# A recurrent-attention and gated-FFN layer on eight cores: a new order of the steps on all engines

## What was changed

Only the table ORDER changes; every step does the same work on the same operands. On TensorE spread.0 moves ahead of ffn.0, k.0 behind q.0, the four v steps are taken apart by ffn.5 to ffn.7, q.2 and k.2 move behind kt.0 and score.0, kv.2 behind score.2, and lin.0 from behind most.2 to a place ahead of most.0 and y.3. On SyncE all the q weights (w.6, w.1, w.0, 1 MB in all) are issued ahead of the first FFN piece (load.0). Part of the scaling changes hands between ScalarE and VectorE (scale.1, scale.11, scale.103, scale.105 and scale.107 to ScalarE, scale.5 and scale.13 to VectorE), and the step qdec.0 goes from GpSimd to VectorE. VectorE runs cast.0 to cast.9 and act.2 to act.10 in long rows, later than before.

```diff
@@ -70,42 +70,42 @@
 
 ORDER = {
     "pe": """
-        warm.0 warm.1 xt.0 xt.1 warm.2 xt.2 qa.0 xt.3 ffn.0 k.0 spread.0 ffn.1 q.0 ffn.2 q.1 spread.1 ffn.3 q.2
-        spread.2 ffn.4 k.1 ffn.5 v.0 v.1 v.2 v.3 ffn.6 kt.0 k.2 score.0 ffn.7 kv.0 kt.1 ffn.8 kv.1 score.1 ffn.9
-        y.0 ffn.10 k.3 kt.2 ffn.11 kv.2 score.2 ffn.12 y.1 ffn.13 q.3 kt.3 ffn.14 score.3 y.2 ffn.15 kv.3 most.0
-        y.3 most.1 rest.0 rest.1 most.2 lin.0 lin.1 lin.2 lin.3 rest.2 most.3 rest.3
+        warm.0 warm.1 xt.0 xt.1 warm.2 xt.2 xt.3 qa.0 spread.0 ffn.0 q.0 ffn.1 k.0 ffn.2 spread.1 q.1 spread.2
+        ffn.3 k.1 ffn.4 v.0 v.1 ffn.5 v.2 ffn.6 v.3 ffn.7 kt.0 q.2 ffn.8 kv.0 score.0 k.2 kt.1 ffn.9 kv.1
+        score.1 ffn.10 y.0 ffn.11 k.3 kt.2 ffn.12 score.2 kv.2 ffn.13 y.1 ffn.14 q.3 kt.3 ffn.15 kv.3 score.3
+        y.2 lin.0 most.0 y.3 most.1 rest.0 rest.1 most.2 lin.1 lin.2 lin.3 rest.2 most.3 rest.3
     """,
     "act": """
-        angle.0 angle.1 turn.0 angle.2 angle.3 turn.1 xh.0 xf.0 xf.1 xh.1 xf.2 xh.2 x8.0 x8.1 x8.2 x8.3 xf.3
-        abs.0 table.0 up.0 abs.1 gate.0 xh.3 scale.2 table.1 w_high.1 up.1 gate.1 scale.4 w_high.2 w_high.3 up.2
-        gate.2 scale.3 gelu.0 gelu.1 gelu.2 gate.3 up.3 gelu.3 scale.5 w_high.5 w_high.6 w_high.7 w_high.8
-        w_high.10 up.4 gate.4 gelu.4 scale.6 turn.2 turn.3 up.5 gate.5 vtok.0 gelu.5 abs.2 table.2 vtok.1 abs.3
-        table.3 vtok.2 vtok.3 up.6 k_tok.0 gate.6 gelu.6 up.7 gate.7 gelu.7 k_tok.1 gate.8 gelu.8 up.8 scale.100
-        gate.9 scale.13 up.9 gelu.9 yv.0 up.10 gate.10 gelu.10 scale.14 k_tok.2 gate.11 gelu.11 up.11 gate.12
-        gelu.12 up.12 scale.104 yv.1 gate.13 gelu.13 up.13 k_tok.3 gate.14 gelu.14 up.14 yv.2 up.15 gate.15
-        gelu.15 yv.3 ffnev.0 tanh.0 ffnev.1 tanh.1 ffnev.2 tanh.2 ffnev.3 tanh.3
+        angle.0 angle.1 angle.2 turn.0 turn.1 xh.0 xf.0 xf.1 xh.1 turn.2 x8.0 x8.1 x8.2 x8.3 xh.2 xh.3 xf.2 xf.3
+        scale.1 angle.3 gate.0 up.0 scale.2 abs.0 table.0 gate.1 up.1 turn.3 gelu.0 gate.2 gelu.1 scale.3 up.2
+        gelu.2 scale.4 up.3 gate.3 w_high.9 w_high.10 w_high.11 scale.6 gelu.3 up.4 gate.4 gelu.4 vtok.0 vtok.1
+        up.5 abs.1 gate.5 gelu.5 table.1 gate.6 up.6 vtok.2 gelu.6 vtok.3 abs.2 up.7 scale.11 gate.7 abs.3
+        k_tok.0 table.2 table.3 w_high.7 gate.8 up.8 gelu.7 gelu.8 k_tok.1 scale.100 gate.9 gelu.9 up.9 up.10
+        gate.10 scale.14 gelu.10 yv.0 up.11 gate.11 gelu.11 scale.103 k_tok.2 gate.12 up.12 scale.104 gelu.12
+        scale.105 gate.13 gelu.13 up.13 scale.107 yv.1 up.14 gate.14 gelu.14 k_tok.3 gate.15 gelu.15 up.15 yv.2
+        ffnev.0 tanh.0 yv.3 ffnev.1 tanh.1 ffnev.2 tanh.2 ffnev.3 tanh.3
     """,
     "dve": """
-        bn.0 aggr.0 bn.1 aggr.1 norm.0 bn.2 aggr.2 norm.1 reduce.0 norm.2 bn.3 aggr.3 scale.0 round.0 norm.3
-        clamp.0 xl.0 reduce.1 clamp.1 xl.1 xl.2 top.0 top.1 scale.1 pair.0 diag.0 round.1 rotk.0 w_scale.0
-        w_scale.1 w_scale.2 w_scale.3 round.2 top.2 w_low.1 xl.3 rotq.0 w_low.2 top.3 pair.1 diag.1 round.3
-        round.4 rotq.1 w_scale.4 w_scale.5 top.4 top.5 pair.2 diag.2 w_scale.6 w_scale.7 round.5 w_scale.8
-        w_scale.9 w_scale.10 w_low.5 w_scale.11 old_back.0 w_high.9 w_low.8 w_low.9 w_high.11 w_low.10 w_low.11
-        rotk.1 reduce.2 reduce.3 clamp.2 v_dec.0 w_low.3 scale.7 round.6 round.7 scale.9 clamp.3 w_low.6 w_low.7
-        v_dec.1 rotq.2 v_dec.2 scale.8 round.8 round.9 scale.10 round.10 mul.0 cast.0 act.0 mul.1 mul.2 cast.1
-        cast.2 rotk.2 act.1 act.2 mul.3 st.0 scale.11 state.0 round.11 cast.3 act.3 mul.4 mul.5 cast.4 act.4
-        cast.5 act.5 scale.12 round.12 mul.6 cast.6 act.6 state.1 mul.7 mul.8 cast.7 cast.8 act.7 act.8
-        scale.101 round.13 st.1 mul.9 cast.9 scale.102 mul.10 cast.10 round.14 rotk.3 act.9 act.10 scale.15
-        state.2 round.15 mul.11 cast.11 act.11 round.100 round.101 round.102 scale.103 round.103 mul.12
-        scale.105 round.104 round.105 cast.12 act.12 st.2 mul.13 scale.107 rotq.3 scale.106 round.106 round.107
-        qdec.2 cast.13 act.13 mul.14 cast.14 act.14 st.3 state.3 qdec.3 mul.15 cast.15 act.15 gated.0 out.0
-        gated.1 out.1 gated.2 out.2 gated.3 out.3
+        bn.0 aggr.0 bn.1 aggr.1 norm.0 bn.2 norm.1 aggr.2 bn.3 aggr.3 top.0 norm.2 norm.3 top.1 xl.0 pair.0 xl.1
+        diag.0 scale.0 round.0 xl.2 xl.3 reduce.0 round.1 clamp.0 w_scale.0 w_scale.1 w_scale.2 w_high.1 w_low.1
+        round.2 w_scale.3 top.2 top.3 rotq.0 pair.1 rotk.0 diag.1 top.4 w_scale.4 w_scale.5 top.5 pair.2 diag.2
+        round.3 w_scale.6 w_high.5 w_low.5 round.4 w_scale.7 w_scale.8 w_scale.9 w_scale.10 w_scale.11
+        old_back.0 w_high.8 w_low.8 w_low.9 w_low.10 w_low.11 mul.0 mul.1 mul.2 scale.5 round.5 round.6 scale.7
+        round.7 reduce.1 reduce.2 reduce.3 clamp.1 clamp.2 clamp.3 scale.8 round.8 v_dec.0 v_dec.1 w_high.2
+        w_high.3 w_low.2 rotq.1 rotk.1 w_low.3 scale.10 v_dec.2 mul.3 mul.4 mul.5 mul.6 scale.9 round.9 round.10
+        round.11 w_high.6 w_low.6 qdec.0 state.0 rotq.2 st.0 w_low.7 mul.7 rotk.2 scale.12 round.12 scale.13
+        round.13 state.1 mul.8 mul.9 cast.0 cast.1 cast.2 cast.3 cast.4 cast.5 cast.6 cast.7 cast.8 cast.9
+        scale.101 act.0 act.1 scale.102 round.14 mul.10 st.1 scale.15 round.15 round.100 round.101 round.102
+        round.103 cast.10 mul.11 cast.11 rotk.3 act.2 act.3 act.4 act.5 act.6 act.7 act.8 act.9 act.10 round.104
+        state.2 mul.12 cast.12 act.11 act.12 round.105 scale.106 round.106 mul.13 cast.13 act.13 qdec.2 st.2
+        round.107 mul.14 cast.14 act.14 rotq.3 state.3 mul.15 cast.15 act.15 st.3 qdec.3 gated.0 out.0 gated.1
+        out.1 gated.2 out.2 gated.3 out.3
     """,
     "pool": """
-        rstd.0 rstd.1 rstd.2 rstd.3 qdec.0 qdec.1
+        rstd.0 rstd.1 rstd.2 rstd.3 qdec.1
     """,
     "sp": """
-        xload.0 xload.1 xload.2 w.0 xload.3 load.0 w.6 w.2 w.1 load.1 load.2 load.3 load.4 w.3 w.4 w.5 small.0
+        xload.0 xload.1 xload.2 xload.3 w.6 w.1 w.0 load.0 load.1 load.2 w.2 w.3 w.4 w.5 load.3 load.4 small.0
         load.5 load.6 load.7 decay.0 load.8 load.9 w_proj.0 load.10 load.11 load.12 load.13 load.14 load.15
         load.100 load.101 load.102 load.103 load.104 load.105 load.106 load.107 store.0 store.1 store.2 store.3
     """,
```

## The computation

```python
def reference(x, w_qkv, w_proj, theta, w_gating, w_linear):      # x: 8 x 512 x 512, float32
    xn = layernorm(x)
    # linear attention with decay, 16 heads of 32, chunks of 128 tokens
    q, k, v = split(xn @ w_qkv.T)                 # heads b h t 32
    q, k = lrpe(q, theta), lrpe(k, theta)         # concat(x cos(theta t), x sin(theta t)): 64 wide
    for each chunk (qi, ki, vi):
        scores = (qi @ ki.T) * diag_decay
        o      = scores @ vi + (qi * q_decay) @ state
        state  = block_decay * state + (ki * k_decay).T @ vi
    s = o @ w_proj.T
    # FFN: operands in float8 e4m3, results in bfloat16
    ff = gelu(xn8 @ w_gating8[0]) * (xn8 @ w_gating8[1])          # 512 -> 2048
    g  = silu(ff8 @ w_linear8)                                    # 2048 -> 512
    return x + s * g
```

## Where the time went without the edit

| | |
|---|---|
| time, median of 3 runs | 137.17 us (136.72 to 138.51) |
| profiled execution, its own time | 135.57 us |
| its span, slowest core | 133.8 us (cores 131.4 to 133.8) |
| TensorE busy | 125.2 us, 94% |
| VectorE busy | 96.1 us, 72% |
| ScalarE busy | 79.4 us, 59% |
| GpSimd busy | 9.1 us, 7% |
| DMA | 20.44 MB, mean 153 GB/s |

### One profiled run, no edit

The page is one execution under the profiler, slowest core; times in us unless marked ns, Lnnn a source line. Parts: engine busy times, 40 slices in busy tenths (PEclk is TensorE's granted clock), DMA queues, the critical chain, the costliest instruction groups (busy, mean ns, idle before and its releaser), DMA issues.

```text
span 133.8 us, 2983 instructions; the slowest of 8 cores (131.4 to 133.8 us)
## 1 busy us (share of the span) xinstructions
PE 125.2 (94%) x1212; PEld 66.2 (49%) x1212; DVE 96.1 (72%) x194; ACT 79.4 (59%) x127; POOL 9.1 (7%) x17
## 2 busy tenths in 40 slices
PE   6998989999999999999999949999999999999970
PEld 2366526454444445756664645557645444444420
DVE  0598999999999999999979893979393000255252
ACT  4599999999999976738577706636150200333300
POOL 2264000041000000000022000000000000000000
PEclk9999999999999999999999999999999999999998
DMA  3999999999998232744431457800000000022022
GB/s 83 238 334 386 398 244 163 331 413 332 331 318 290 32 137 69 250 162 157 143 110 65 156 143 205 256 37 5 5 0 5 0 0 0 0 78 78 0 78 78
DMA packets 6204, 20.44 MB, mean 153 GB/s; under 512 B 688, under 2 KB 816, under 8 KB 5936
## 3 DMA queue, kind: packets, MB, share of 16 engines
q1 hardware_dynamic: 6048, 20.20, 47.6%
q10 hardware_dynamic: 144, 0.07, 0.2%
HBM read 19.21 MB, written 1.05 MB: 151 GB/s over the span
## 4 chain that ended last, share of the span: by engine, by line
PE 65%; ACT 16%; DVE 9%; issue 3%; DMA 3%; DVEq 0%; ACTq 0%
PE s_ps L833 11%; PE s_ps L726 8%; PE gate_ps L741 8%; PE up_ps L741 7%; PE y_ps L714 6%; PE job_ps L821 5%; PE y_ps L796 5%; PE y_ps L788 3%; DMA ident_th<-in_ident_th 3%; PE s_ps L764 3%; PE up_ps L821 3%; PE gate_ps L821 3%; ACT wg L371 2%; PE s_ps L754 2%; PE job_ps L714 2%
## 5 line engine op out<-in xcount | busy, mean ns | idle before, releaser
L741 PE MATMUL gate_ps<-x,wg 128*128 128x512 fp8e4 (+1 forms) x68 | 16.7, 367 | 2.0 <-DVE wl L470 1.7
L741 PE MATMUL up_ps<-x,wg 128*128 128x512 fp8e4 x64 | 16.4, 379 | 0.0
L636 DVE SCALAR_TENSOR_TENSOR trig<-trig 128x512 bf16<-128x512 bf16 x4 | 2.8, 691 | 17.4 <-ACT trig L449 17.4
L833 PE MATMUL s_ps<-wpT,yT 128*128 128x512 f32 x32 | 14.4, 598 | 0.1
L440 ACT ACTIVATE act<-up_ps 128x512 bf16<-128x512 f32 x16 | 9.4, 585 | 6.2 <-PE up_ps L741 6.2
L440 ACT ACTIVATE gate<-gate_ps 128x512 bf16<-128x512 f32 x16 | 9.5, 592 | 6.0 <-PE gate_ps L741 5.5
L606 DVE TENSOR_TENSOR st<-s_ps,decay 128x2048 f32<-128x2048 f32 x4 | 9.2, 2289 | 2.7 <-PE y_ps L796 2.6
L407 ACT ACTIVATE gate<-gate 128x512 bf16<-128x512 bf16 x16 | 9.8, 626 | 0.3
L741 PEld LDWEIGHTS up_ps<-x,wg 128*128 128x128 f16 x64 | 6.3, 98 | 7.3
L741 PEld LDWEIGHTS gate_ps<-x,wg 128*128 128x128 f16 x68 | 5.9, 97 | 7.9 <-DVE wl L470 1.9
L833 PEld LDWEIGHTS s_ps<-wpT,yT 128*128 128x128 f32 x32 | 5.9, 190 | 6.8 <-issue 6.6
(11 more groups left out here) (109 smaller groups left out, 249.1 us busy)
## 6 DMA issues: line engine op xcount, KB each, us to landing
ring<-in_w_gating SPq DMA_DIRECT2D x16, 512.0 KB, 10.4
ring<-in_w_linear SPq DMA_DIRECT2D x8, 512.0 KB, 4.1
wl<-in_w_qkv SPq DMA_DIRECT2D x3, 512.0 KB, 9.2
xin<-in_x SPq DMA_DIRECT2D x4, 256.0 KB, 4.6
yT<-in_w_qkv SPq DMA_DIRECT2D x2, 512.0 KB, 18.1
decay<-in_decay SPq DMA_DIRECT2D x1, 1024.0 KB, 15.1
wpT<-in_w_proj SPq DMA_DIRECT2D x1, 1024.0 KB, 13.3
out<-xn SPq DMA_DIRECT2D x4, 256.0 KB, 2.0
```

Source lines behind the costliest of these rows:

```text
L741: ins = nc.tensor.matmul(ps[:, c * CH:(c + size) * CH], wg8[:, n % W8_RING, i, kb, :], x8[:, c:c + size, kb, :], start=kb == 0, stop=kb == ...
L833: ins = nc.tensor.matmul(bank_part, yT[:, kb, n * P:(n + 1) * P], wpT[:, kb, cols], start=kb == 0, stop=kb == KB - 1)
```

## Forecast, written ahead of the run

The prediction took TensorE to bound the kernel (busy 125.2 of 133.8 us), so only idle stretches could be won. Its terms, -1.3 + 0.8 - 0.5 = -1.0 us, gave 136.2 us, range 133.9 to 138.7.

## Measured

New time over old: 1.027, so slower.

The changed kernel took 140.40 us (median of 4 runs, 139.32 to 142.01), the kernel before 137.62 us (median of 4, 136.72 to 138.51): the ratio is 1.027, 95% interval 1.021 to 1.033, slower. The profiled execution took 140.62 us with a span of 138.8 us on its slowest core. In the runs of the experiments the cores of one die mostly had a lower granted clock, so spans there are those of the four cores of the other die, beside the same cores of the kernel before on the same chip.

The account below looks back on a forecast made before the run.

Parts of the forecast that it names:

- wait for instructions: TensorE's 1.74 us idle before the FFN step behind the third group's scores; most won back, about 1.3 us on the slowest core.
- 0.8 us lost at the start: First FFN step: 768 KB more weights ahead of its piece and later scaling put ffn.0 near 15.5 us, losing about 0.8 us.
- the later first FFN step: TensorE's ffn.0 at the start, expected near 15.5 us instead of 13.80.
- wait for the first spread: TensorE's 0.46 us wait at the start, expected to come back, counted as 0.5 us won.
- moved lin.0: Near the end: it fills time in which TensorE was busy anyway, and the tail stays; no gain counted.
- strongest counter-case: TensorE waits two or three more times for about 1 us, instruction gap only moves; 139 us; slower by over 2% 0.12.

Follow-up runs that it names:

- all three versions that put back only some of the steps: The changed kernel with the old order of first loads, 146.19 us; with only top.0 behind norm.2 and norm.3, 145.55 us; with old loads and k.0 early, 143.53 us.

## Looking back

### Why the prediction was wrong

- **The outcome.** Forecast were 136.2 us (133.9 to 138.7) and most likely no change beyond 2%; the kernel took 140.4 us against 137.6, outside the range and to the other side. Its bound was read rightly: TensorE has the same matmuls, and what changed is how long it stands idle and at which clock it goes on. Of the three terms (1.3 us won from a wait for instructions, 0.8 us lost at the start, 0.5 us of that won back) the first had the wrong sign, and the other two, 0.3 us lost together, came to 1.4 to 1.8.
- **The start was called nearly even (0.8 us lost, 0.5 us won back); by the times in the trace it is the larger part of the loss.** By the first transposition of rotated keys the kernel before has done one projection more (2.59 us) and one FFN step less (1.73 us). Core 6 gets there as follows, first in the kernel before, then in the changed one (timelines):

```profile
51.21 0.82 PE L754 MATMUL s_ps<-ident_th,k_rot 128*128 128x128 f32 x6
53.34 0.85 PE L754 MATMUL s_ps<-ident_th,k_rot 128*128 128x128 f32 x6 [0.34 <-ACT v_tok L415]
```

  The mean of the eight cores is 51.30 us before, so with equal work 51.30 + 1.73 - 2.59 = 50.44 us; the changed kernel gets there at 51.88, with its 0.34 us wait for the last eviction of v left out. That is 1.44 us late, 1.78 with that wait, of 2.75 us that its cores lose on the mean. On four cores VectorE stood 2.2 to 2.6 us before a maximum over weights that had not landed, with two normalisations behind it that TensorE needed first, and TensorE waited 2.4 to 3.1 us. The forecast saw the later first FFN step (15.5 us forecast, 15.4 to 17.4 measured), but of the 1.7 us it counted 0.8 as lost without working out where the rest comes back, and it read one core alone. The wait for the first spread, which it counted as won back, fell only from 0.47 to 0.20 us on the mean.
- **The cause of the start is not one step but the new order of all engines, as far as the runs go.** With the old order of the first loads TensorE's FFN began at 13.1 to 13.9 us, and it was no further at 52 us; with the k projection early as well, neither (136.9 us on the mean of four cores at nearly full clock, the changed kernel 136.4, before 133.5). The waits moved to the scales of the weights, the second piece and the evictions, 0.5 to 1.6 us each; VectorE and ScalarE have next to no free time there (19.2 and 20.0 of 20 us busy in 16 to 36 us before). With all engines in the old order up to 40 us two cores at full clock reached the transposition at 52.8 and 53.6 us, where the kernel before would be at 53.0 with the same work. But the time did not come back: that version ended 2.7 us behind, with a new wait of 1.4 to 1.6 us where the two orders meet. So the late start is read from the trace, and no run has undone it without a wait of its own.
- **The instruction wait was named rightly and its change was wrong in sign.** The forecast took the 1.74 us gap behind the third group's scores for a wait for instructions, against the trace, which named VectorE, and expected about 1.3 us back, since longer steps would come between the small ones there. They do not: kv.2 and score.2 only change places and stay side by side. With the last 12 FFN pieces cut to 8 columns that gap fell from 6.5 to 0.65 us over the eight cores of the kernel before, so the reading holds. But the new order has more of what causes it. It puts kv.0 directly ahead of score.0, so three times instead of twice 112 small matmuls run in a row in 2.6 us while pieces are still being loaded, and the stops of the changed kernel (TensorE idle between two of these matmuls, with no semaphore to wait for) lie in just these three pairs: 1.8 us a core on the mean, where the kernel before has 0.8. That their number comes from the pairs is read from the places of the stops and not isolated by a run. Cut pieces take 0.9 us from the mean core of the kernel before (133.1 to 132.3), and the gap between the two kernels falls from 2.9 us with whole pieces (136.4 against 133.5) to 1.8 us (134.1 against 132.3; another chip). So the stops are about 1.1 us of it, and 1.8 us are left for the start and the clock; the profiled executions give 1.0 us, and 1.44 + 0.34 + 1.0 = 2.8 us is their whole loss of 2.75. In the version with the k projection early, cut pieces took 2.7 us, 0.9 of which they take from the kernel before too: 1.8 of the 3.4 us that it was behind. So the shares hold for the changed kernel and are not firm.
- **The clock is a part that the forecast left out.** In the profiled execution of the kernel before every core kept the full clock from 10 us to its last 2 us; in that of the changed one two cores fell to about half of it (0.57 over 4 us) behind idle stretches, while others with as long a wait did not. On four cores of one chip, on which the kernel before ran at a mean clock of 0.996, the changed one had 0.989; with cut pieces, on another chip, it was 0.988 against 0.998. Were all of this delay, it would be an estimated 1.0 and 1.3 us (the differences times a span of some 135 us), in part inside the lateness of the start; how much of it is was not isolated.
- **The slowest core decides, and the forecast was worked out on one core.** Core 6 was 2.65 us late at the transposition (of which about 0.45 us by its clock) and lost 4.0 us in three stops; core 3, with the same program, had one stop of 0.33 us. Cores that differ by 2.4 us before differ by 6.2 after.
- **The moved lin.0 is neutral, as forecast:** TensorE runs without a gap from there to the end (on core 7 from 98 us) on all cores.
- The forecast's own strongest counter-case, two or three waits of about 1 us at the start and an instruction gap that only moves to the next dense pair, then 139 us, is what happened, and still a little short: the gap did not move, it multiplied.

The main cause of the measured 2.7% is that TensorE stands idle longer in two places: the new order's late start, on the mean 1.4 to 1.8 of the 2.75 us by the times in the trace, and waits for instructions inside the small attention matmuls while FFN pieces are in flight, about 1.0 to 1.1 us, which cut pieces all but remove. Open is what sets the moment at which an instruction packet begins to move (some stops of 1.1 to 1.4 us stayed with hardly any piece data in flight), and how much of the lateness is the clock.

### What to carry to other kernels

Where VectorE and ScalarE are full, as here in 16 to 36 us, a step that waits for a load delays all that stands behind it on its engine; before putting it early, look at when the load lands on the worst core, not on the median. Count small matmuls in a row where large transfers run: here a packet of 16,384 bytes of instructions was used up by about 125 matmuls with their weight loads, and a stop without a semaphore at the same matmul on several cores was the sign. And the waits that were taken away at the start, with the other engines full, came back one hand-over later in all three versions that put back only some of the steps; undo the order of all engines together to see what it costs, and look for a new wait where the two orders meet.

### What the runs showed of the hardware

- TensorE went on 2.2 to 3.1 us after an instruction packet began to move, in all 18 stops of the two profiled executions; the packet itself moved for 0.9 to 1.8 us. The Trainium skill, "Runtime: NRT & Kernel Launch", section "Instruction fetch mechanics", has instructions fetched in blocks of 16 KiB, 256 instructions, and calls the cost of crossing one mostly hidden. The size agrees (packets of 16,384 bytes, some 250 matmuls and weight loads between two stops), and mostly hidden does too: 126 of the 144 packets of that queue in the two executions brought no stop. The 18 that did cost 0.3 to 2.2 us each, 4.0 us on one core.
- In the changed kernel's profiled execution the DMA rates of neighbouring cores differed while weights were loaded: cores 0, 2, 4 and 6 moved 127 to 150 GB/s in 5 to 10 us, cores 1, 3, 5 and 7 226 to 252. In the kernel before all eight had 254 to 304 in that stretch.
